# The first MLP of a two-layer block: from dense experts to rows sorted by expert

### Which function is being tuned?

```python
# attn(xn): grouped-query attention, then its own 8 experts (top 2) in a second MLP stage
def ffn(x, W1, Wg, W2, Ws1, Wsg, Ws2, gate_w, gate_b, biases):   # x: 4 x 512 x 256, 7 experts of H = 256, TOP_K = 3
    output = expert(x, Ws1, Wsg, Ws2)                             # silu(x @ w1) * (x @ wg) @ w2, shared
    gate_probas = softmax(x @ gate_w + gate_b)
    _, topk_idxs = top_k(gate_probas + biases, TOP_K)
    topk_probas = take_along_axis(gate_probas, topk_idxs)
    topk_probas = topk_probas / sum(topk_probas)
    for e in range(7):
        w_e = sum(topk_probas * (topk_idxs == e), axis=-1)
        output = output + expert(x, W1[e], Wg[e], W2[e]) * w_e[..., None]
    return output
xn = layernorm(x)
x = x + attn(xn, ...) + ffn(xn, ...)                              # layer 0
xn = layernorm(x)
x = x + linear_attention(xn, ...) + ternary_mlp(xn, ...)          # layer 1
```

### What does the change do?

The seven routed experts are computed only for the tokens that chose them. From the routing a rank of each token within its expert is formed (matmuls with a triangular matrix), and from it a slot in a table of 30 blocks of 256 rows sorted by expert. GpSimd scatters the normalised rows to that table in DRAM (48 indirect DMAs of 128 rows), which the front part has filled with zeros. During body 0, which now is written out apart from the loop, the MLP steps are the shared expert's (8 units of 256 tokens); the routed experts' weights are split there and their parts stored to DRAM. Bodies 1 to 3 carry 10 blocks each: the block's rows and its expert's weights, picked by an index read at run time, are loaded, the rows transposed and split, the MLP computed; ScalarE copies the result out and it is stored to a second table. In the first three loops of the second MLP stage GpSimd gathers the rows back (48 indirect DMAs), and VectorE adds them, weighted, to `acc`. The output bank's weighted sums on VectorE during the bodies are gone.

```diff
@@ -23,6 +24,14 @@
 NE = 8
 GW = 8 * (2 * B - 1)
 HF, HM = 256, 128
+BT = 256
+NRT, TOP = 7, 3
+SHARED = B * L // BT
+ROUTED = (B * L * TOP + NRT * (BT - 1)) // BT
+PER_BODY = ROUTED // (B - 1)
+assert PER_BODY * (B - 1) == ROUTED and PER_BODY % 2 == 0 and SHARED % 2 == 0
+UP, DN = 4 * HF, 2 * HF
...
+STEPS_FIRST, STEPS_REST = 3 * SHARED + 2, 3 * PER_BODY + 2
+PLACES_FIRST = dict(start=2, qkv=1, rope=4, split0=4, split1=2, qt=(5,), p1=range(3, 44, 6), negm=2, mt=(), av=0, ot=1,
+                    ao=0, wo=1)
+PLACES_REST = dict(start=2, qkv=1, rope=4, split0=4, split1=3, qt=(2, 6), p1=range(2, 44, 5), negm=2, mt=(4,), av=0,
+                   ot=1, ao=1, wo=1)
+SPLITS = {("split", 0): 0, ("qt", 0): 1, ("p1", 0): 2, ("p1", 11): 3, ("p1", 22): 4, ("p1", 33): 5, ("mt", 3): 6}
+def layer1_body(places, steps, first):
+    slot, sent = [0], [0]
     body = []
+    def scatter():
+        if first and sent[0] < B * NT and ("split", 1) in body:
+            body.append(("scat", sent[0]))
+            sent[0] += 1
     def experts(n):
         for _ in range(n):
-            if slot[0] < SLOTS:
+            if slot[0] < steps:
                 body.append(("x", slot[0]))
                 slot[0] += 1
-
-    experts(PLACES["start"])
-    body += [("qkv", t) for t in range(NT)]
-    experts(PLACES["qkv"])
-    body.append(("rope", 0))
-    experts(PLACES["rope"])
-    body.append(("split", 0))
-    experts(PLACES["split0"])
-    body.append(("split", 1))
-    experts(PLACES["split1"])
+            scatter()
...
+        def ffn_unit(b, n):
+            return n if isinstance(b, int) else SHARED + PER_BODY * (b - 1) + n
...
+        def pe_rows(eng, b, n):
+            r = PER_BODY * (b - 1) + n
+            eng.wait_ge(rows_in[n % 2], loads(b, n))
+            eng.wait_ge(FS["xt_done"], r + 1)
+            for k in range(DK):
+                for i in range(2):
+                    ins = eng.transpose(XTB[:, k * BT + i * P:k * BT + (i + 1) * P],
+                                        xs[n % 2][:, i * D + k * P:i * D + (k + 1) * P], idf[:, :])
+            ins.then_inc(FS["xt_full"], 1)
+        def pe_gate(eng, b, n):
+            u = ffn_unit(b, n)
+            if not isinstance(b, int):
+                eng.wait_ge(FS["xt_done"], PER_BODY * (b - 1) + n + 2)
+                eng.wait_ge(up_in[n % 2], loads(b, n))
+            elif n == 0:
+                eng.wait_ge(FS["split"], 1)
+            least(eng, FS["silu"], u)
+            pe_ffn_up(eng, b, n, 0, GB).then_inc(FS["g_full"], 1)
+        def pe_lin(eng, b, n):
+            least(eng, FS["t_done"], ffn_unit(b, n))
+            pe_ffn_up(eng, b, n, 1, UB).then_inc(FS["u_full"], 1)
+        def pe_ffn_up(eng, b, n, j, bank):
+            (wh, wl), (xh, xl) = ffn_up_view(b, n), ffn_x(b, n)
+            for m in range(2):
+                cols = slice(m * P, m * P + P)
+                ins = three(eng, bank[:, m * BT:(m + 1) * BT],
+                            [(wh[:, j, k, cols], wl[:, j, k, cols], xh[k], xl[k]) for k in range(DK)])
+            return ins
+        def pe_ffn_down(eng, b, n):
+            u = ffn_unit(b, n)
+            eng.wait_ge(FS["lo_done"], u + 1)
+            least(eng, FS["o_free"], u)
+            if not isinstance(b, int):
+                eng.wait_ge(dn_in[n % 2], loads(b, n))
+            wh, wl = ffn_dn_view(b, n)
+            for i in range(2):
+                tok = [slice(m * BT + i * P, m * BT + (i + 1) * P) for m in range(2)]
+                ins = three(eng, OB[:, i * D:(i + 1) * D],
+                            [(hid_h[n % 2][:, tok[m]], hid_l[n % 2][:, tok[m]], wh[:, m, :], wl[:, m, :])
+                             for m in range(2)])
+            ins.then_inc(FS["o_full"], 1)
+        def act_rows_hi(eng, b, n):
+            eng.wait_ge(FS["xt_full"], PER_BODY * (b - 1) + n + 1)
+            eng.wait_ge(FS["u_full"], ffn_unit(b, n) - 1)
+            eng.activation(xs_h[n % 2][:, :], XTB[:, :], ACT.Copy).then_inc(FS["xt_hi"], 1)
+        def dve_rows_lo(eng, b, n):
+            eng.wait_ge(FS["xt_hi"], PER_BODY * (b - 1) + n + 1)
+            eng.tensor_tensor(xs_l[n % 2][:, :], XTB[:, :], xs_h[n % 2][:, :].bitcast(F32), ALU.subtract)\
+               .then_inc(FS["xt_done"], 1)
...
+        def dve_ffn_product(eng, b, n):
+            u = ffn_unit(b, n)
+            eng.wait_ge(FS["u_full"], u + 1)
+            eng.wait_ge(FS["silu"], u + 1)
+            eng.tensor_tensor(hid_t[n % 2][:, :], hid_t[n % 2][:, :], UB[:, :], ALU.mult).then_inc(FS["t_done"], 1)
+        def act_ffn_hi(eng, b, n):
+            u = ffn_unit(b, n)
+            eng.wait_ge(FS["t_done"], u + 1)
+            least(eng, FS["o_full"], u - 1)
+            eng.activation(hid_h[n % 2][:, :], hid_t[n % 2][:, :], ACT.Copy).then_inc(FS["hi_done"], 1)
...
+        def act_ffn_out(eng, b, n):
+            eng.wait_ge(FS["o_full"], ffn_unit(b, n) + 1)
+            eng.wait_ge(y_out2[n % 2], loads(b, n))
+            eng.activation(ys[n % 2], OB[:, :], ACT.Copy).then_inc(FS["o_free"], 1)
+        def dve_shared_add(eng, n):
+            eng.wait_ge(FS["o_full"], n + 1)
+            mine = acc[:, 2 * n:2 * n + 2, :]
+            eng.tensor_tensor(mine, mine, OB[:, :].rearrange("p (t d) -> p t d", d=D), ALU.add)\
+               .then_inc(FS["o_free"], 1)
+        def ffn_step(k, who, eng, b):
+            first = isinstance(b, int)
+            units = SHARED if first else PER_BODY
+            n, s = divmod(k - 1, 3)
+            if k == 0 or (s == 0 and n < units and n + 1 < units):
+                if not first:
+                    if who == "pe":
+                        pe_rows(eng, b, n + 1)
+                    elif who == "act":
+                        act_rows_hi(eng, b, n + 1)
+                    elif who == "dve":
+                        dve_rows_lo(eng, b, n + 1)
+            if k == 0:
+                return
+            if n < units:
+                if s == 0 and who == "pe":
+                    pe_gate(eng, b, n)
+                elif s == 0 and who == "act":
+                    act_ffn_silu(eng, b, n)
+                elif s == 1 and who == "pe":
+                    pe_lin(eng, b, n)
+                elif s == 1 and who == "dve":
+                    dve_ffn_product(eng, b, n)
+                elif s == 2 and who == "act":
+                    act_ffn_hi(eng, b, n)
+                elif s == 2 and who == "pool":
+                    pool_ffn_lo(eng, b, n)
+            if (s == 2 and n > 0) or n == units:
+                if who == "pe":
+                    pe_ffn_down(eng, b, n - 1)
+                elif who == "act" and not first:
+                    act_ffn_out(eng, b, n - 1)
+                elif who == "dve" and first:
+                    dve_shared_add(eng, n - 1)
...
+        def dve_gathered(eng, b, t):
+            eng.wait_ge(gath_in[t % GATHERS], 16 * (T // GATHERS * b + t // GATHERS + 1))
+            eng.wait_ge(XM["acc_done"], 16 * b + 2 * ((2 * t + 1) // 4) + 2 + 2)
+            w = wsel[:, bass.ds(b, 1), t:t + 1].rearrange("p o t -> p (o t)")
+            eng.scalar_tensor_tensor(out=acc[:, t, :], in0=gath[t % GATHERS], scalar=w, in1=acc[:, t, :],
+                                     op0=ALU.mult, op1=ALU.add).then_inc(FS["g_added"], 1)
+        def pool_gather(eng, b, t):
+            g = T * b + t
+            if g >= GATHERS:
+                eng.wait_ge(FS["g_added"], g - GATHERS + 1)
+            eng.indirect_dma_start(out=gath[t % GATHERS], out_offset=None, in_=y_sort,
+                                   in_offset=bass.IndirectOffsetOnAxis(ap=slot_i[:, b, t:t + 1], axis=0))\
+               .then_inc(gath_in[t % GATHERS], 16)
...
+        def bodies1(eng):
+            yield 0, BODY_FIRST
+            with eng.Fori(1, B) as b:
+                yield b, BODY_REST
...
+            link(eng.tensor_tensor(tri_, along(n_blk, [P, E, E]), tri_s[:, 0:E, 0:E], ALU.mult))
+            link(eng.tensor_reduce(first_blk, tri_, AX.X, ALU.add))
+            link(eng.scalar_tensor_tensor(out=slot_of, in0=along(first_blk, [P, T, E]), scalar=float(BT),
+                                          in1=rank[:, 0:T, 0:E], op0=ALU.mult, op1=ALU.add))
+            for k in range(TOP):
+                link(eng.scalar_tensor_tensor(out=mine, in0=gsc[:, :, 0:E], scalar=float(k), in1=slot_of,
+                                              op0=ALU.is_equal, op1=ALU.mult))
+                link(eng.tensor_reduce(slot_f[:, k, :], mine, AX.X, ALU.add))
+            eng.tensor_copy(slot_i[:, :, :], slot_f[:, :, :]).then_inc(FS["slots_ready"], 1)
+            link(eng.tensor_tensor(last_blk, first_blk, n_blk, ALU.add))
+            link(eng.tensor_tensor(late_, across(jth, [P, ROUTED, E]), along(last_blk, [P, ROUTED, E]), ALU.is_ge))
+            link(eng.tensor_reduce(gsl[:, 0:ROUTED], late_, AX.X, ALU.add))
+            eng.tensor_scalar(blk_i, gsl[:, 0:ROUTED], float(E - 1), None, ALU.min)\
+               .then_inc(FS["blocks_ready"], 1)
```

(218 more changed lines are left out.)

348 lines of the change are left out of this document (194 added, 154 removed).

### What does the profiler show before the change?

The page is one execution under the profiler, slowest core; times in us unless marked ns, Lnnn a source line. Parts: engine busy times, 40 slices in busy tenths (PEclk is TensorE's granted clock), DMA queues, the critical chain, the costliest instruction groups (busy, mean ns, idle before and its releaser), DMA issues.

```text
span 919.3 us, 16609 instructions
## 1 busy us (share of the span) xinstructions
PE 816.2 (89%) x5448; PEld 633.8 (69%) x5448; DVE 564.8 (61%) x1107; ACT 399.4 (43%) x702; POOL 377.4 (41%) x312
## 2 busy tenths in 40 slices
PE   2889989889989889989889999788999984999996
PEld 1677835768744768754768753667888873888885
DVE  6678823467832486841576841549787696656755
ACT  3352275343266434257344257243534432533532
POOL 5433323333313253323253314213554435656756
PEclk9999999979999999999999999988999997999998
DMA  5301100101100011000000000040100001011110
GB/s 168 127 1 35 36 1 1 48 0 36 36 1 1 3 46 36 23 13 1 3 0 36 1 19 1 1 161 18 34 17 17 18 1 46 2 68 50 41 45 23
DMA packets 11704, 27.88 MB, mean 30 GB/s; under 512 B 1920, under 2 KB 4352, under 8 KB 11392
## 3 DMA queue, kind: packets, MB, share of 16 engines
q1 hardware_dynamic: 9344, 23.99, 7.4%
q0 software_dynamic: 576, 2.10, 0.7%
q10 hardware_dynamic: 1728, 0.98, 0.4%
HBM read 16.57 MB, written 2.10 MB: 20 GB/s over the span
## 4 chain that ended last, share of the span: by engine, by line
PE 69%; DVE 10%; issue 8%; ACT 6%; POOL 4%; DMA 1%; ACTq 1%; DVEq 0%; POOLq 0%; SPq 0%
PE PS L408 44%; PE PS L1332 4%; PE PS L1297 4%; ACT union L847 3%; PE PS L1432 3%; PE PS L1453 2%; PE PS L1322 2%; PE PS L1295 2%; PE PS L1309 2%; POOL hid_l L486 1%; PE PS L1282 1%; PE PS L614 1%; DVE oTs L1119 1%; DMA gb_s<-bias_f_dram 1%; DVE hid_t L480 1%
## 5 line engine op out<-in xcount | busy, mean ns | idle before, releaser
L486 POOL TENSOR_TENSOR hid_l<-hid_t,hid_h 128x512 fp32r<-128x512 f32 x96 | 132.3, 1380 | 283.2 <-ACT hid_h L473 282.9
L408 PE MATMUL PS<-xTh,Wh 128*128 128x512 f32 x384 | 166.9, 435 | 19.0 <-DVE hid_t L480 14.1
L408 PE MATMUL PS<-xTh,Wl 128*128 128x512 f32 x384 | 154.5, 402 | 0.0
L408 PE MATMUL PS<-xTl,Wh 128*128 128x512 f32 x384 | 154.1, 401 | 0.0
L473 ACT ACTIVATE hid_h<-hid_t 128x512 fp32r<-128x512 f32 x96 | 60.6, 631 | 178.0 <-DVE hid_t L480 141.8
L498 DVE SCALAR_TENSOR_TENSOR acc<-PS,comb,acc 128x256 f32<-128x256 f32 x256 | 108.8, 476 | 41.7 <-PE PS L408 38.1
L408 PE MATMUL PS<-Wh,hid_h 128*128 128x256 f32 x384 | 115.3, 300 | 11.1 <-POOL hid_l L486 11.1
L480 DVE TENSOR_TENSOR hid_t<-hid_t,PS 128x512 f32<-128x512 f32 x96 | 65.8, 686 | 81.4 <-PE PS L408 79.9
L467 ACT ACTIVATE hid_t<-PS 128x512 f32<-128x512 f32 x96 | 57.2, 595 | 133.4 <-PE PS L408 132.8
L408 PE MATMUL PS<-Wl,hid_h 128*128 128x256 f32 x384 | 109.7, 286 | 0.0
L408 PE MATMUL PS<-Wh,hid_l 128*128 128x256 f32 x384 | 109.3, 285 | 0.0
(11 more groups left out here) (225 smaller groups left out, 1617.7 us busy)
## 6 DMA issues: line engine op xcount, KB each, us to landing
wraw<-w_ffn_dram SPq DMA_DIRECT2D x9, 768.0 KB, 4.3
wraw<-w_moe_dram SPq DMA_DIRECT2D x8, 384.0 KB, 3.1
acc<-x_dram SPq DMA_DIRECT2D x4, 512.0 KB, 6.4
xc_h<-xTh SPq DMA_DIRECT2D x4, 512.0 KB, 3.2
xc_l<-xTl SPq DMA_DIRECT2D x4, 512.0 KB, 3.8
traw<-w_tern_dram SPq DMA_DIRECT2D x1, 2048.0 KB, 9.6
xd_h<-xTh SPq DMA_DIRECT2D x4, 512.0 KB, 3.2
xd_l<-xTl SPq DMA_DIRECT2D x4, 512.0 KB, 3.8
```

The lines of the kernel that those rows point to most:

```text
L408: ins = eng.matmul(psum, lhs, rhs, start=first and n == 0, stop=last and n == 3 * len(pairs) - 1)
L486: eng.tensor_tensor(hid_l[n % 2][m][:, :], hid_t[h % 2][:, :], hid_h[n % 2][m][:, :].bitcast(F32), ALU.subtract).then_inc(s["lo_done"], 1)
```

### How fast was the old version?

| | |
|---|---|
| time, median of 3 | 921.76 us (921.04 to 923.91) |
| the profiled execution | span 919.3 us, first to last instruction; 16,609 instructions |
| busy | PE 816.2 us (89%), DVE 564.8 (61%), ACT 399.4 (43%), POOL 377.4 (41%) |
| chain that ended last | PE 69%, DVE 10%, issue 8%, ACT 6%, POOL 4%, DMA 1% |
| DMA | 27.88 MB, mean 30 GB/s |
| granted TensorE clock, mean | 0.965 of full speed |

### What happened to the run time?

The edit cost 9.6% of the run time.

The kernel takes 1011.4 us (median of 4, 1006.5 to 1015.6) against 922.8 before (one execution more than in the table above): ratio 1.096, 95% interval 1.091 to 1.101. It is slower by about 89 us.

What follows compares the result with a forecast made beforehand. The prediction took TensorE to bound the four attention bodies. From 921.8 us it took 45 (bodies 1 to 3) and 5 (body 0), and added 11 (second expert stage) and 2 (clearing): 885 us, range 845 to 930.

Steps and rivals of the forecast that it cites:

- the clearing: At the start of the kernel: clearing the sorted rows may cost 2 us.
- Both come near to full: 11 us longer.: Second expert stage: gathers add 67 us on GpSimd, sums 23 us on VectorE; the stage grows by 11 us.
- Of the 20 us a body that TensorE is spared in bodies 1 to 3 I count 15, together 45 us.: Attention bodies 1 to 3: of 20 us of TensorE time spared a body, 15 reach the end, 45 us together.
- The count of matmuls: First MLP in the four bodies: matmuls fall from 273 to 164 us, transposes add 14, sparing TensorE about 95 us.
- The premise that TensorE alone bounds the bodies: Four attention bodies: TensorE is the bound, being busy for 130.3 of 141 us in body 1.
- In the row-maximum stretch VectorE was to become the limit: Row-maximum stretch of a body: VectorE, already busy 8.2 of 10 us, becomes the limit with half the filler gone.
- I leave body 0 a gain of 5 us.: Body 0: 33 us of matmuls spared, but slot arithmetic, weight splits, stores and 48 scatters leave a gain of 5 us.
- The scatters' price: Body 0: if each indirect DMA holds GpSimd 1.39 us, 48 scatters take 67 us in a stretch of about 40.
- The rival named (indirect DMAs of 2.5 us): Indirect DMAs hold GpSimd some 2.5 us: body 0 grows 40 us, expert stage 50, time 955 us; slower given 0.16.

### Why was the prediction wrong?

The forecast was 885 us (845 to 930, faster with a chance of 0.79); the kernel takes 1011 us. The main cause of the loss is that the gathers of the routed results stand in the step that uses them: in the second expert stage VectorE waited 49.3 us for gathered rows, and with the gathers issued two slots earlier, and nothing else changed, the kernel took 973.9 us, 37.5 us less. The rest is that most of what TensorE was spared in the attention bodies did not reach the end, while the transfers, splits and copies that came with it did. The sum missed by 126 us, or 130 between the two profiled executions: 57 in bodies 1 to 3, 46 in the second expert stage, 18 in body 0 with the clearing ahead of it, and 9 in layer 1 and the end.

- **The second expert stage takes 48 gathers and 48 sums more: "Both come near to full: 11 us longer."** This step failed, and it is the largest single cost: the stage grew by 57 us. The loads were about right (a gather holds GpSimd 1 us; with the gathers ahead of time the stage is 19 us longer than before), but the sum counted only busy time. It did not look at which step issues a gather and which one waits for it. Both are the same step, so the 2.65 us of flight stood in a circle of 6.1 us that no engine's load shows.
- **"Of the 20 us a body that TensorE is spared in bodies 1 to 3 I count 15, together 45 us."** This step failed, and it is the largest miss of the sum: the bodies became 12 us longer instead of 45 shorter. The count of matmuls was right: busy time multiplied by the mean granted clock, an estimate of the time at full clock, fell from 370 to 311 us, 59 less where the forecast had 60. But the busy time itself fell by only 40 us, as the clock sank from 0.96 to 0.90, and TensorE's idle time in the three bodies grew by 52 us, from 39 to 91. The premise that TensorE alone bounds the bodies, read from its 130 busy of 141 us, was too strong by itself: in the kernel before, with a third of the MLP's products left out and nothing else, 91 us of matmuls gave 41 us, 45% and not 75%. There some 23 us went into the lower clock and 25 into new waits. In the row-maximum stretch VectorE was to become the limit; it came level (28.75 of 33.20 us against TensorE's 29.84), and that stretch did become 8 us shorter.
- **What the bodies took on was left out of that term.** Loading a block's weights for 16 of 128 partitions gave 21 us back: 1.5 MB a block delays the next block's rows, which land in 6.7 us instead of 3.0. Then the order of the steps: the copies of MLP results and of transposed rows stand ahead of the split of q and k on ScalarE, and its second part starts 28.1 us after the projection where it was 14.8. With small loads alone it was 24.3 us; with seven MLP steps moved back as well 11.4, and bodies 1 to 3 took 402 us, 23 less than before the change. The steps moved on every engine at once, so that it is their place on ScalarE that counts is read from its waits and not shown by a run.
- **"I leave body 0 a gain of 5 us."** It ends 15 us later. The scatters' price was set too high (1.39 us against 0.96, or 1.27 from one to the next), and yet with the few other instructions between them they take up 65 us on GpSimd, about the 67 of the forecast. Beside them runs a chain that the sum did not have: one raw buffer, seven times load, split, split, next load, about 12.7 us a turn. Loading the raw weights for 16 of 128 partitions gave 1 us; with that and the scatters cut to a third body 0 ended 12 us earlier.
- **The rival named (indirect DMAs of 2.5 us) was the wrong one,** and that its time, 955 us, was on the right side is luck. Its own terms (body 0 longer by 40 us, the stage by 50, the other terms kept) add up to 969 us. The price per gather was low; its place was what cost.
- **A term that the sum did not have: the end.** Layer 1, which the change does not touch, ends 9 us later, and 7.8 of these lie after the last store is issued: 12.1 us, before the change 4.3. The profile's views show nothing there, but the records of the traces do: GpSimd's last instruction but for its semaphores, a drain, takes 8.24 us after the change and 0.40 before. In all runs with 96 indirect DMAs it took 8.24 us, with 64 of them 5.62, with none 0.40, which is 0.08 us for each.
- **Left open.** What else holds body 0 with both chains shortened, and what the scatters cost there by themselves, was not tried. Nor was what gives back the most of the gain when the MLP steps are moved.

### What carries over to other kernels?

For an asynchronous transfer, compare the step that issues it with the step that waits for it before adding up busy times; when both are the same and the issuer hangs on the waiter, the flight counts in full each time, and issuing two slots earlier was worth 37.5 us here. A busy share of 92% does not say what sparing that engine is worth: leave out a part of its work in the kernel as it is and measure, which here gave 45% of what was spared, and look at the granted clock, which took about a quarter. Work put between two stages as filler is in the way on every engine that runs it in order, so its own late inputs become waits of the main chain.

### What did the runs show of the hardware?

An indirect DMA of 128 rows of 1 KB holds GpSimd for 0.96 us in most cases (the first scatter 2.2, the longest gather 1.8), and two in a row start 1.27 us apart. From issue to landing the gathers on the chain of the expert stage took 2.65 to 2.83 us in twelve of 18 rows, and 3.4 to 4.1 in the others. The Trainium skill, "DMA: Bandwidth & Descriptors", section "Anatomy of one DMA — SWDGE (gpsimd) path", gives 2.0 us plus the bytes over 436 GB/s, which for 128 KB makes an estimate of 2.3 us; the trace is a little above it. Each of them also cost 0.08 us in GpSimd's drain at the end of the program (8.24 us after 96, 5.62 after 64, 0.40 after none).

TensorE's granted clock was lower where it waited more. In body 0 after the change TensorE was busy 4.70 of 10 us from 66 to 76 us and 7.13 of the next 10; from 86 to 106 us its granted clock was 0.66 of full speed, between its two levels of 1.2 and 2.4 GHz, where before the change it was 1.00 throughout, with TensorE busy for more than 9.6 of each 10 us from 66 to 106 us (windows of the two profiles; mean of the whole execution 0.908 against 0.965). At the start of body 2 after the change, after a wait of 5.1 us, the clock was 0.50 from 338 to 344 us, the lower level, and matmuls of 256 columns start 0.21 us apart instead of 0.12, so part of what the saved matmuls gave was lost in slower ones.
